# Attention with standard deviations: two phases of key tiles a head, and totals by accumulating DMA

### What does this kernel compute?

```python
q = einsum('oc,bct->bot', Wq, x) + bq;  k, v likewise from kv
attn = softmax(where(mask, (q * d**-0.5) @ k, -inf))     # per head, 1024 x 1024
mean = attn @ v
ex2  = attn @ (v * v)
std  = sqrt(relu(ex2 - mean * mean))
out  = (instance_norm(x) * std + mean) * mask
```

### Which lines change?

The eight key tiles of a head are taken in two phases of four instead of three (three, three and two), and scores and maxima alternate strictly, a maximum first. VectorE adds its partial sum once in each of the two phases. ScalarE squares the next head's v directly behind the first phase and its copy of the products; the square root moves from the last phase of the group's first head to that of its second. For heads 1 to 3 of a group GpSimd adds tiles 3 to 7 straight into `added`, and a DMA that accumulates adds VectorE's partial sum to it; head 0 keeps GpSimd's addition. The waits on totals become one semaphore for each head of a group. GpSimd's multiplication by the standard deviation moves from the second head to the third.

```diff
-    TILES = ((0, 1, 2), (3, 4, 5), (6, 7))
-    ORDER = ("SMMSMSMMSSMS", "SMMSMSMMSSMS", "SMMSMSMS")
+    TILES = ((0, 1, 2, 3), (4, 5, 6, 7))
...
-        totalled = sem("totalled")
+        totalled = [sem(f"totalled{i}") for i in range(GH)]
...
+        def wait_total(eng, g, j):
+            gg, s = g + j // GH, j % GH
+            if is_last(gg) and s >= LATE:
+                eng.wait_ge(late_total, s - LATE + 1)
+            elif exists(gg):
+                eng.wait_ge(totalled[s], 16 * (gg + 1))
...
-                        n = job = 2 * TILES[p][0]
-                        for what in ORDER[p]:
-                            if what == "S":
-                                scores(g, j, n // 2, n % 2)
-                                n += 1
-                            else:
-                                if job == 2 and j == 1 and exists(g - 1):
-                                    pe.wait_ge(sums_taken, 2 * g)
-                                if has_head(g, j + 2):
-                                    mx.max_job(pe, g, j + 2, job)
-                                job += 1
+                        for n in range(2 * TILES[p][0], 2 * TILES[p][-1] + 2):
+                            if n == 2 and j == 1 and exists(g - 1):
+                                pe.wait_ge(sums_taken, 2 * g)
+                            if has_head(g, j + 2):
+                                mx.max_job(pe, g, j + 2, n)
+                            scores(g, j, n // 2, n % 2)
...
-                    late = head - 1 - (4 * LAST + LATE) if is_last(g) else 0
-                    wait(act, totalled, head - 1 - max(late, 0))
-                    wait(act, late_total, late)
+                    wait_total(act, g, j - 2)
...
-                        if p == 1 and j and has_head(g, j + 1):
+                        if p == 0 and has_head(g, j + 1):
                             square_v(g, j + 1)
-                        if p == 2 and j == 3 and has_head(g, j + 2):
-                            square_v(g, j + 2)
                         if p == 1 and j == 0 and exists(g - 2):
                             normalise(g - 2)
                             relu(g - 2)
-                        if p == 2 and j == 0 and exists(g - 2):
+                        if p == 1 and j == 0 and exists(g - 1):
+                            take_sums(g - 1)
+                        if p == 1 and j == 1 and exists(g - 2):
                             root(g - 2)
-                        if p == 2 and j == 0 and exists(g - 1):
-                            take_sums(g - 1)
...
-                        if p:
-                            add_first(g, j, p - 1)
+                        add_first(g, j, p)
...
             def add_last(g, j, n):
                 head, kt = 4 * g + j, n + 4
+                to = added[:, j, :] if j else last5[:, :]
...
-                    pool.tensor_tensor(last5[:, :], probs[:, j % 2, 3, :], probs[:, j % 2, 4, :], ALU.add
+                    pool.tensor_tensor(to, probs[:, j % 2, 3, :], probs[:, j % 2, 4, :], ALU.add
                                        ).then_inc(last_added, 1)
...
-                pool.tensor_tensor(added[:, j, :], last5[:, :], first3[:, j % 2, :], ALU.add).then_inc(totalled, 1)
+                    pool.tensor_tensor(added[:, 0, :], last5[:, :], first3[:, 0, :], ALU.add
+                                       ).then_inc(totalled[0], 16)
+                else:
+                    pool.dma_start(added[:, j, :], first3[:, j % 2, :], accum_op=ALU.add).then_inc(totalled[j], 16)
...
-                    if j == 1 and exists(g - 2):
+                    if j == 2 and exists(g - 2):
                         times_std(g - 2)
-                    if j == 2 and exists(g - 2):
                         plus_mean(g - 2)
```

More of the change, by code:

```diff
@@ L852, in sums @@
             def sums(f, jobs):
-                late = (GH - LATE) if is_last(f) else 0
-                pe.wait_ge(totalled, 4 * f + 4 - late)
-                wait(pe, late_total, late)
+                for j in range(GH):
+                    wait_total(pe, f, j)
                 pe.wait_ge(max_taken, jobs)
@@ L952, in _ @@
             square_v(0, 0)
-            square_v(0, 1)
             def body(g):
@@ L996, in add_first @@
                 dve.wait_ge(probs_ready, 2 * KT * head + 6)
-                late = head - 1 - (4 * LAST + LATE) if is_last(g) else 0
-                if half == 0:
-                    wait(dve, totalled, head - 1 - max(late, 0))
+                if half == 0 and not (is_last(g) and j - 2 >= LATE):
+                    wait_total(dve, g, j - 2)
                 dve.tensor_reduce(first3[:, j % 2, cols], probs[:, j % 2, 0:3, cols].rearrange("p k q -> p q k"),
@@ L1006, in add_late @@
                 if j == LATE:
-                    dve.wait_ge(totalled, head)
+                    wait_total(dve, LAST, 0)
                 dve.wait_ge(probs_ready, 2 * KT * head + 10)
@@ L1092, in add_last @@
                 head, kt = 4 * g + j, n + 4
+                to = added[:, j, :] if j else last5[:, :]
                 pool.wait_ge(probs_ready, 2 * KT * head + 2 * kt + 2)
                 if n == 0:
-                    wait(pool, totalled, head)
-                    pool.tensor_tensor(last5[:, :], probs[:, j % 2, 3, :], probs[:, j % 2, 4, :], ALU.add
+                    if j:
+                        wait(pool, sums_ready, 2 * g)
+                    else:
+                        wait_total(pool, g - 1, 0)
+                    pool.tensor_tensor(to, probs[:, j % 2, 3, :], probs[:, j % 2, 4, :], ALU.add
                                        ).then_inc(last_added, 1)
@@ L1099, in add_last @@
                     pool.wait_ge(last_added, 4 * head + n)
-                    pool.tensor_tensor(last5[:, :], last5[:, :], probs[:, j % 2, kt, :], ALU.add
-                                       ).then_inc(last_added, 1)
+                    pool.tensor_tensor(to, to, probs[:, j % 2, kt, :], ALU.add).then_inc(last_added, 1)
             def total(g, j):
@@ L1106, in total @@
                 pool.wait_ge(last_added, 4 * head + 4)
-                pool.wait_ge(first_added, 2 * head + 2)
+                settled_wait(pool, first_added, 2 * head + 2)
                 if j == 0:
                     wait(pool, sums_ready, 2 * g)
-                pool.tensor_tensor(added[:, j, :], last5[:, :], first3[:, j % 2, :], ALU.add).then_inc(totalled, 1)
+                    pool.tensor_tensor(added[:, 0, :], last5[:, :], first3[:, 0, :], ALU.add
+                                       ).then_inc(totalled[0], 16)
+                else:
+                    pool.dma_start(added[:, j, :], first3[:, j % 2, :], accum_op=ALU.add).then_inc(totalled[j], 16)
             def divide(f):
```

### What does the profiler show before the change?

The page is one execution under the profiler, slowest core; times in us unless marked ns, Lnnn a source line. Parts: engine busy times, 40 slices in busy tenths (PEclk is TensorE's granted clock), DMA queues, the critical chain, the costliest instruction groups (busy, mean ns, idle before and its releaser), DMA issues.

```text
span 2645.7 us, 46907 instructions
## 1 busy us (share of the span) xinstructions
PE 2579.3 (97%) x11008; PEld 1447.2 (55%) x11008; DVE 2128.5 (80%) x3336; ACT 1692.3 (64%) x2983; POOL 1863.0 (70%) x791
## 2 busy tenths in 40 slices
PE   7999999989999999999999999999999999999994
PEld 5888888755454544445454444545444444454441
DVE  6555555568888888888888888888888888888885
ACT  4333333236777777777777777777777777777775
POOL 1000000027899999999999999999999999999992
PEclk9999999989999999999999999999999999999997
DMA  6666666632333333333343333333333333433332
GB/s 249 231 230 228 225 224 226 209 98 74 90 98 103 104 99 104 98 97 97 103 104 106 102 99 97 97 104 104 101 101 100 101 99 97 105 102 97 97 83 73
DMA packets 220422, 327.75 MB, mean 124 GB/s; under 512 B 90400, under 2 KB 140576, under 8 KB 220384
## 3 DMA queue, kind: packets, MB, share of 16 engines
q1 hardware_dynamic: 220384, 327.29, 42.3%
HBM read 190.58 MB, written 101.97 MB: 111 GB/s over the span
## 4 chain that ended last, share of the span: by engine, by line
PE 76%; issue 1%; DMA 1%; ACT 0%; DVE 0%; POOL 0%; SPq 0%; POOLq 0%; ACTq 0%; DVEq 0%
PE pv L848 35%; PE score L836 21%; PE qk_max L139 18%; PE qk_max L862 2%; DMA recip<-recip_rows 0%; DMA recip_rows<-recip_m 0%; POOL sq L1118 0%; DMA v_sb_<-v_rows 0%; POOL mean_ L1117 0%; SPq L128 0%; DVE maxima L149 0%; POOLq L656 0%; SPq L787 0%; ACT sq L945 0%; DMA recip_mask<-mask_rows 0%
## 5 line engine op out<-in xcount | busy, mean ns | idle before, releaser
L149 DVE TENSOR_REDUCE maxima<-qk_max 128x1 f32<-128x512 f32 x2048 | 1260.9, 683 | 209.4 <-PE qk_max L139 209.2
L915 ACT ACTIVATE probs<-score 128x512 f32<-128x512 f32 x2048 | 1110.5, 597 | 450.3 <-PE score L836 399.2
L848 PE MATMUL pv<-probs,vv_sb 128*64 128x512 f32 x4096 | 963.3, 602 | 0.0
L1100 POOL TENSOR_TENSOR last<-last,probs 128x1024 f32<-128x1024 f32 x378 | 899.2, 2379 | 32.4
L836 PE MATMUL score<-q_sb,k_sb 99*128 99x512 f32 x2048 | 813.7, 418 | 11.2 <-PEq L209 6.7
L1096 POOL TENSOR_TENSOR last<-probs 128x1024 f32<-128x1024 f32 x126 | 299.2, 2375 | 678.7 <-ACT probs L915 678.7
L139 PE MATMUL qk_max<-k_sb,q_sb 97*128 97x512 f32 x2048 | 713.0, 399 | 2.3 <-DMA k_sb<-mask_bias_rows 2.3
L836 PEld LDWEIGHTS score<-q_sb,k_sb 99*128 99x128 f32 x2048 | 387.1, 189 | 407.0 <-issue 289.4
L848 PEld LDWEIGHTS pv<-probs,vv_sb 128*64 128x64 f32 x4096 | 259.9, 136 | 500.9 <-issue 419.9
L1000 DVE TENSOR_REDUCE first<-probs 128x512 f32<-128x1536 f32 x256 | 485.6, 1897 | 2.3 <-ACT probs L915 2.3
L139 PEld LDWEIGHTS qk_max<-k_sb,q_sb 97*128 97x128 f32 x2048 | 389.2, 190 | 99.4 <-issue 13.6
(11 more groups left out here) (73 smaller groups left out, 1680.5 us busy)
## 6 DMA issues: line engine op xcount, KB each, us to landing
q_sb<-q_hi SPq DMA_DIRECT2D x256, 128.0 KB
k_sb<-k_hi SPq DMA_DIRECT2D x256, 128.0 KB
raw<-x SPq DMA_DIRECT2D x32, 512.0 KB, 6.5
raw<-kv SPq DMA_DIRECT2D x32, 512.0 KB, 3.3
q_hi<-out_hi SPq DMA_DIRECT2D x32, 512.0 KB, 2.7
q_lo<-out_lo SPq DMA_DIRECT2D x32, 512.0 KB, 4.0
k_hi<-out_hi SPq DMA_DIRECT2D x32, 512.0 KB, 2.7
k_lo<-out_lo SPq DMA_DIRECT2D x32, 512.0 KB, 3.5
```

What stands on the lines that cost most here:

```text
L149: dve.tensor_reduce(self.maxima[:, at:at + 1], self.qk_max[:, (n // 2 + 1) % 2, n % 2, :], AX_X, ALU.max).then_inc(self.max_taken, 1)
L848: mm = pe.matmul(pv[64 * half:64 * half + 64, :], vv_sb[:, j, kt, :], probs[:, j % 2, kt, cols], start=(kt == 0), stop=(kt == KT - 1))
L915: act.activation(probs[:, j % 2, kt, cols], score[:, bank_of(i), :], ACT.Exp, scale=SCALE).then_inc(probs_ready, 1)
L1100: pool.tensor_tensor(last5[:, :], last5[:, :], probs[:, j % 2, kt, :], ALU.add).then_inc(last_added, 1)
```

### How fast was the old version?

| what | value |
|---|---|
| time, median of 3 runs | 2646.74 us (2645.29 to 2649.22) |
| the profiled execution: its own time | 2647.44 us |
| its span in the profile | 2645.7 us |
| TensorE busy (matmuls) | 2579.3 us, 97% of the span |
| VectorE | 2128.5 us, 80% |
| GpSimd | 1863.0 us, 70% |
| ScalarE | 1692.3 us, 64% |
| DMA engines, mean busy share | 42.3% |
| chain of waits, share of TensorE | 76%: products 35%, scores 21%, maxima 18%, row sums 2% |

### What did the forecast say?

The prediction took TensorE, working without a gap in the attention stage, as the bound. It summed 2647 - 46 + 69 + 20 + 20, less a few us of old waits, to about 2703 us and took 2700, range 2650 to 2735.

### Faster or slower?

New time over old: 1.0039, so close to no change.

The changed kernel took 2657.10 us (median of 6 runs, 2655.40 to 2659.48) against 2646.66 us for the kernel before (6 runs): a ratio of 1.0039, with a 95% interval from 1.0027 to 1.0051. That is slower, as forecast, and inside the range; but it is 10.4 us, where the forecast had 53.

The account below looks back on a forecast made before the run.

Parts of the forecast that it names:

- One change-over less a head: TensorE, attention stage: changing between 8 and 12 products and scores costs about 0.36 us; one less a head gains 46 us.
- The second phase's first exponential ends about 1.85 us in: Second phase: exponentials wait for the products' copy and two squarings; eighth score at 4.15 us instead of 3.6, 69 us lost.
- The first phase loses 0.16 us: First phase of each head: exponentials every 0.55 us against scores every 0.47, three banks between; 20 us lost.
- The square root pushes into the next head: One head in four, after the square root: table loads of 1.28 us each delay exponentials; 0.6 us a group, near 20 us.
- A few us of old waits go: Waits in the kernel before: a few us were subtracted from the forecast sum for them.
- If the banks absorb ScalarE's lateness: Score banks between TensorE and ScalarE: only the saved change-overs are left, about 2601 us; chance of faster 0.14.
- GpSimd's additions buy nothing: GpSimd, three heads of four: one of five additions less, off the chain, no gain unless accumulating DMAs land late.

### Why the direction was right and the size wrong

The main cause of the measured outcome: taking two phases instead of three a head gave TensorE about 47 us, as forecast, and ScalarE's two squarings of v, moved ahead of the second phase's exponentials, took about 43 us of it back (1.34 us a group of four heads) through waits of the scores for their PSUM banks. A bank that comes up again after two tiles instead of three took another 15 us, the square root 8 us and the ends of the stage about 4 us; 15 us of waits in the kernel before are to be set against these. With the squarings alone put behind those exponentials again, in three heads of four, the kernel took 2621.1 us instead of 2657.1, faster than the kernel before (2646.7 to 2647.9). With two more operations of the squarings' size at the same place it took 2737.9 us in a single run, 0.62 us more in each second phase.

Point by point:

- *One change-over less a head, 0.36 us, 46 us in all.* Right. Blocks without waits became 0.88 us shorter a group and the products 0.60 us, 0.37 us a head, 47 us over 128 heads.
- *The second phase's first exponential ends about 1.85 us in, the fourth score waits for it, and the eighth comes 0.54 us late: 69 us.* The first half holds: exponentials began 1.23 us into the phase (1.31 in head 0) and the fourth score waited. The size failed at one step, the spacing of exponentials. I took 0.55 us from six exponentials in 3.37 us; but the second and the fourth of those had waited for their scores (they came 0.63 and 0.67 us after the one before, the others 0.48 to 0.50). Eight in a row behind the squarings take 4.00 us, and (4.00 - 0.60) / 7 is 0.49 us. So, once late, the scores lose 0.02 us each to ScalarE and not 0.09. With 0.06 us less for each of the four spacings from the fourth score to the eighth, the forecast's 0.54 us would have been about 0.30, an estimate. Measured, the waits are 0.40, 0.31 and 0.31 us in heads 0 to 2 of a group, and 0.80 in head 3.
- *Head 3's larger wait* was not in the sum: the last score of a group has its bank from two tiles before, not three (0.24 us in the kernel before, 0.48 now). With the banks simply in turn this phase lost 0.48 us and the kernel took 2642.2 us. All second phases together cost 1.82 us a group, 58 us over 32 groups, nearly the 69 of the forecast, but a quarter of it by a wait that I hadn't seen.
- *The first phase loses 0.16 us, 20 us.* Wrong, by the same spacing: at 0.49 us the three banks carry eight scores at 0.47, and first phases without the square root run at 3.93 us, free of waits.
- *The square root pushes into the next head, 0.6 us a group.* Right in kind, 0.26 us in size (4.19 against 3.93): 8 us instead of 20. The eight exponentials behind it took 4.00 us as well, so the same spacing fits; no run took this term apart.
- *A few us of old waits go.* They were 0.47 us a group, 15 us. Half of that is the last score's bank, which did not go but is counted again, larger, in the 58 us.
- *If the banks absorb ScalarE's lateness, 2601 us.* They don't absorb it where it is 1.23 us, but they do where the exponentials begin 0.77 us into the phase: so came the 2621.1 us. The 20 us between are mostly what that kernel keeps: the squarings in one head of four, the square root, and the last score's bank, 0.94 us a group or 30 us, against the 15 us of old waits.
- *GpSimd's additions buy nothing.* Right: with the accumulating DMAs undone and the rest kept, the kernel took 2656.7 us.

By these sizes, 47 and 15 us gained and 58 and 8 lost leave about 4 us; the trace has 4.9 us over thirty groups. The forecast didn't see the rest of the loss, at the ends. The last two heads took 6.6 us longer: about 3.0 of it at TensorE's lower clock, and about 1.7 because eight more products (0.21 us each) are left for the end, which the start of the stage gives back (its first row sums came 2.5 us earlier). The rest, some 2 us, is scores that waited longer for exponentials: their blocks take 16.5 us there against 14.4 before. No run took the end apart, and another run of nearly the same kernel, with the accumulating DMAs undone, spent only 1.7 us at the lower clock.

The right spacing could have been read beforehand. In the kernel before, in its last heads, scores come without maxima between them and ScalarE sets the pace (ScalarE timeline):

```profile
2585.92 3.04 ACT L915 ACTIVATE probs<-score 128x512 f32<-128x512 f32 x6
```

Six in 3.04 us, of which the last takes 0.60, are 0.49 us from one to the next. The Trainium skill, page "ScalarE: Activation LUTs", section "What ACT_TABLE_LOAD costs", gives an ACTIVATE with immediate scale and bias 186 ns and 0.833 ns an element, with about 93 ns of overlap between successive ones; for 512 elements that is an estimate of 0.52 us from start to start. The trace has 0.49, so the page is 7% high and still closer than my 0.55.

### What carries over to other kernels?

Before using the spacing of a group of instructions as an engine's rate, look at whether they were waiting for input: find the same instructions in a place where their input is ready ahead. An engine that is busy for 70% of the time can still set the pace of another one through a few buffers; what counts is the work that stands between the event it waits for and the first buffer it must give back. When phases are merged, look for every small operation that rode in the gap that goes away, and give it a place behind the urgent work, not ahead of it.

### What did the runs show of the hardware?

- TensorE's granted clock went to 0.50, its lower level (1.2 GHz), for some 3 us in the middle of a busy stretch: at 2587 us it had only waited 0.85 us for exponentials and then run five scores over 2.7 us, and it came back by 2591 us. Sixteen products then took 4.97 us instead of 3.65. With the accumulating DMAs undone, a wait of 0.86 us and the same work left the clock at 1.00 (sixteen products in 3.65 us), and a wait of 0.91 us one head later was followed by a fall. In the kernel before, whose waits in the same heads are 0.2 to 0.7 us, the clock stayed at 1.00 through all of this stretch. What decides between these cases is open.
- A gap of 0.12 us cost about twice that: the score behind it started 0.35 us after the maximum before it instead of 0.23, and the maximum behind that score again 0.34 us later (1518.40, 1518.75, 1519.09).
- An accumulating DMA of 512 KB from SBUF to SBUF landed 5.5 us after its issue and kept GpSimd busy for 0.88 us instead of 2.4 for the addition. Many of GpSimd's additions and multiplications of 128x1024 beside it took 2.64 to 2.71 us; with these DMAs undone they took 2.35 to 2.41.
